# An LSTM step on one core: f and o of half 0 in one PSUM bank, a cell scan of three elements, and another order of waits and products

## What was changed

- Banks: `fo_ps[q]` takes the place of `f_ps` and `o_ps`; it has f of both halves and o of half 0 for one block parity. f of half 0 opens it with the start flag. `zero_forget`, `f_zeroed` and its waits are gone, and so are waits of the x products for `forget_ready`. o of half 0 now waits for `forget_ready`, as it writes the bank that the sigmoid of f reads. One bank becomes a spare for set-up.
- Waits: `kept` waits for `forget_ready` alone. `cell` of half 0 names `kept_ready` first and `ig_ready[0]` second; `cell` of half 1 names `ig_ready[1]` alone.
- The scan: records of three elements (`SLOTS` = 3, 24 elements a scan), multiply then add. g lies in one row's slot 2, i's tanh in the other row's slot 1, f·c in that row's slot 2; one activation still writes both through `gates_of`.
- The order of products: f's four of k = 0, i and g of half 0 (four), f's four of k = 1, two more `hi` of i and g, two `lo` of f, two `low_weight`, two `lo` of f: f is done with the 20th. Then four `lo` of half 0 (24th), all twelve of half 1 (36th), and o.

```
-        SLOTS = 4
+        SLOTS = 3
...
-        f_ps = pb("f_ps", [P, 2 * KC, BT, N])
-        o_ps = [pb(f"o_ps{q}", [P, 4, BT, N]) for q in range(2)]
+        fo_ps = [pb(f"fo_ps{q}", [P, 4, BT, N]) for q in range(2)]
+        spare_ps = pb("spare_ps", [P, 512])
...
+        def gates_of(scan, h):
+
+            flat = scan[:, h].rearrange("p d s -> p (d s)")
+            first, apart = SLOTS - 1, SLOTS * N - 1
+            return flat[:, first:first + 2 * apart].rearrange("p (g x) -> p g x", g=2)[:, :, 0:SLOTS * (N - 1) + 1:SLOTS]
...
-                    nc.scalar.activation(slot(scan_in[r][:, h], 2), ig_ps[q][h][:, 0:2, s, :], ACT.Tanh,
+                    nc.scalar.activation(gates_of(scan_in[r], h), ig_ps[q][h][:, 0:2, s, :], ACT.Tanh,
...
                 dve.wait_ge(forget_ready, t + 1)
-                if t > 0:
-                    for h in HALVES:
-                        dve.wait_ge(c_ready[h], t)
-                nc.vector.tensor_tensor(slot(scan_in[r][:, :, 0], 3), forget[r][:], slot(cells[r][:], 3),
+                nc.vector.tensor_tensor(slot(scan_in[r][:, :, 1], 2), forget[r][:], slot(cells[r][:], 2),
                                         ALU.mult).then_inc(kept_ready, 1)
...
+                if h == 0:
+                    dve.wait_ge(kept_ready, t + 1)
                 dve.wait_ge(ig_ready[h], t + 1)
-                dve.wait_ge(kept_ready, t + 1)
                 nc.vector.tensor_tensor_scan(cells[1 - r][:, h], scan_in[r][:, h, 0], scan_in[r][:, h, 1], 0.0,
-                                             ALU.add, ALU.mult).then_inc(c_ready[h], 1)
+                                             ALU.mult, ALU.add).then_inc(c_ready[h], 1)
...
-                if 0 < n < NB - 1 and s < 4:
-                    zero_forget(n + 1, s)
...
-                return gate == I or (gate == O and h == 0)
+                return gate == I or (gate == F and h == 0)
...
-                    if CHUNKS[s // KC][1] == F or s >= BT // 2 and CHUNKS[s - BT // 2][1] == F:
-                        pe.wait_ge(forget_ready, n * BT + s + 1)
...
-                if 0 < n < NB - 1 and 0 < s <= 4:
-                    pe.wait_ge(f_zeroed, 4 * (n - 1) + s)
                 pe.wait_ge(hi_made[0], t)
...
-                pe.wait_ge(ig_ready[1], t)
-                if first:
-                    pe.wait_ge(ig_rescaled[1], 1)
-                for gate in (G, I):
-                    hi(gate, 1, 0)
...
                 for h in HALVES:
                     hi(F, h, 1)
                     low_weight(F, h, 1)
-                hi(G, 0, 1)
+                for gate in (G, I):
+                    hi(gate, 0, 1)
                 pe.wait_ge(lo_made[0], t)
                 for h in HALVES:
                     lo(F, h, 0)
+                for gate in (G, I):
+                    low_weight(gate, 0, 1)
                 pe.wait_ge(lo_made[1], t)
                 lo(F, 0, 1)
                 lo(F, 1, 1).then_inc(f_summed, 1)
 
-                hi(I, 0, 1)
-                for gate in (G, I):
-                    low_weight(gate, 0, 1)
                 for gate in (G, I):
                     lo(gate, 0, 0)
                 lo(G, 0, 1)
                 lo(I, 0, 1).then_inc(ig_summed[0], 1)
 
-                for gate in (G, I):
-                    low_weight(gate, 1, 0)
-                for gate in (G, I):
-                    hi(gate, 1, 1)
-                for gate in (G, I):
-                    low_weight(gate, 1, 1)
+                pe.wait_ge(ig_ready[1], t)
+                for k in range(KC):
+                    for gate in (G, I):
+                        hi(gate, 1, k)
+                    for gate in (G, I):
+                        low_weight(gate, 1, k)
...
                 for h in HALVES:
-                    if h == 1:
+                    if h == 0:
+                        pe.wait_ge(forget_ready, t + 1)
+                    else:
                         pe.wait_ge(ig_ready[0], t + 1)
```

More of the change, by code:

```diff
@@ L135, in lstm_modulated_residual @@
         r_ps = side_ps[:, D:D + KC * P]
[L136 to L139, removed]
+        condT_ps = spare_ps[:, 0:KC * N].rearrange("p (k s) -> p k s", k=KC)
+        max_row_ps = spare_ps[0:1, P:2 * P]
+        max_all_ps = spare_ps[:, 2 * P:2 * P + 1]
         x_loaded = [sem(f"x_loaded{q}") for q in range(2)]
@@ L197, in lstm_modulated_residual @@
         kept_ready = sem("kept_ready")
-        f_zeroed = sem("f_zeroed")
         o1_read = sem("o1_read")
@@ L225, in o_at @@
         def o_at(q, h):
-            return o_ps[q][:, 0] if h == 0 else ig_ps[q][0][:, 2]
+            return fo_ps[q][:, KC] if h == 0 else ig_ps[q][0][:, 2]
         def slot(scan, i):
             return scan[..., i:SLOTS * N:SLOTS]
+        def gates_of(scan, h):
+            flat = scan[:, h].rearrange("p d s -> p (d s)")
+            first, apart = SLOTS - 1, SLOTS * N - 1
+            return flat[:, first:first + 2 * apart].rearrange("p (g x) -> p g x", g=2)[:, :, 0:SLOTS * (N - 1) + 1:SLOTS]
         def by_step(rows):
@@ L303, in step @@
                 act.wait_ge(f_summed, t)
-                nc.scalar.activation(forget[r][:], f_ps[:, KC * q:KC * q + KC, s, :], ACT.Sigmoid,
+                nc.scalar.activation(forget[r][:], fo_ps[q][:, 0:KC, s, :], ACT.Sigmoid,
                                      scale=unscale_reg).then_inc(forget_ready, 1)
@@ L315, in step @@
                     act.wait_ge(c_ready[h], t + 1)
-                    nc.scalar.activation(tc[r][h][:], slot(cells[1 - r][:, h], 3), ACT.Tanh,
+                    nc.scalar.activation(tc[r][h][:], slot(cells[1 - r][:, h], 2), ACT.Tanh,
                                          scale=0.5).then_inc(tc_ready[h], 1)
@@ L343, in _ @@
             act.wait_ge(first_f_summed, 1)
-            nc.scalar.activation(forget[0][:], f_ps[:, 0:KC, 0, :], ACT.Sigmoid).then_inc(forget_ready, 1)
-            rescale(f_ps[:, 0:KC]).then_inc(f_rescaled, 1)
-            act.wait_ge(scan_set, 2 * 4)
+            nc.scalar.activation(forget[0][:], fo_ps[0][:, 0:KC, 0, :], ACT.Sigmoid).then_inc(forget_ready, 1)
+            rescale(fo_ps[0][:, 0:KC]).then_inc(f_rescaled, 1)
+            act.wait_ge(scan_set, 2 * 3)
             for h in HALVES:
                 act.wait_ge(first_ig_summed[h], 1)
-                nc.scalar.activation(slot(scan_in[0][:, h], 2), ig_ps[0][h][:, 0:2, 0, :], ACT.Tanh).then_inc(ig_ready[h], 1)
+                nc.scalar.activation(gates_of(scan_in[0], h), ig_ps[0][h][:, 0:2, 0, :], ACT.Tanh).then_inc(ig_ready[h], 1)
                 rescale(ig_ps[0][h][:, 0:2]).then_inc(ig_rescaled[h], 1)
@@ L358, in _ @@
                 act.wait_ge(c_ready[h], 1)
-                nc.scalar.activation(tc[0][h][:], slot(cells[1][:, h], 3), ACT.Tanh, scale=0.5).then_inc(tc_ready[h], 1)
-            rescale(o_ps[0][:, 0:1])
+                nc.scalar.activation(tc[0][h][:], slot(cells[1][:, h], 2), ACT.Tanh, scale=0.5).then_inc(tc_ready[h], 1)
+            rescale(fo_ps[0][:, KC:KC + 1])
             rescale(ig_ps[0][0][:, 2:3]).then_inc(o_rescaled, 1)
@@ L384, in _ @@
                 nc.vector.memset(slot(scan_in[q][:, :, 0], 1), 1.0).then_inc(scan_set, 1)
-                nc.vector.memset(slot(scan_in[q][:, :, 1], 1), 1.0).then_inc(scan_set, 1)
-                nc.vector.memset(slot(scan_in[q][:, :, 1], 3), 1.0).then_inc(scan_set, 1)
+                nc.vector.memset(slot(scan_in[q][:, :, 1], 0), 1.0).then_inc(scan_set, 1)
             dve.wait_ge(condT_ready, 1)
@@ L463, in hidden @@
                                         ALU.mult).then_inc(full_made[h], 1)
[L465 to L469, removed]
             def hidden_lo(t, h):
@@ L675, in gate_at @@
                 block = (0, 3, 1, 2)[gate]
-                to = (ig_ps[q][h][:, 0], ig_ps[q][h][:, 1], f_ps[:, KC * q + h], o_at(q, h))[gate]
+                to = (ig_ps[q][h][:, 1], ig_ps[q][h][:, 0], fo_ps[q][:, h], o_at(q, h))[gate]
                 return to, slice(block * HID + h * P, block * HID + h * P + P), block * KC + h
             def opens_bank(h, gate):
-                return gate == I or (gate == O and h == 0)
+                return gate == I or (gate == F and h == 0)
             CHUNKS = ((0, I), (0, G), (0, F), (1, F), (1, I), (1, G), (0, O), (1, O))
@@ L731, in side @@
                 if n == NB - 1:
-                    warm_up(1, o_ps[0])
+                    warm_up(1, spare_ps)
                 if n + 1 < NB:
@@ L826, in recurrence @@
                 lo(I, 0, 1).then_inc(ig_summed[0], 1)
-                for gate in (G, I):
-                    low_weight(gate, 1, 0)
-                for gate in (G, I):
-                    hi(gate, 1, 1)
-                for gate in (G, I):
-                    low_weight(gate, 1, 1)
+                if first:
+                    pe.wait_ge(ig_rescaled[1], 1)
+                pe.wait_ge(ig_ready[1], t)
[4 more added lines that the diff above has]
+                        low_weight(gate, 1, k)
                 for gate in (G, I):
@@ L837, in recurrence @@
```

(15 more changed lines are left out.)

## The program it belongs to

```
xW = einsum('ntd,dk->ntk', x, Wx) + b
def step(carry, xw_t):
    prev_h, prev_c = carry
    a = xw_t + prev_h @ Wh
    i = sigmoid(a[:, :H]); f = sigmoid(a[:, H:2*H]); o = sigmoid(a[:, 2*H:3*H])
    g = tanh(a[:, 3*H:])
    next_c = f * prev_c + i * g
    next_h = o * tanh(next_c)
x = x + hs                                    # hs: all next_h
ys = cond / sqrt(256)
d = rsqrt(einsum('bi,io->bo', ys * ys, weight * weight) + 1e-8)
x = x + einsum('bsi,io->bso', x * ys[:, None, :], weight) * d[:, None, :]
```

## Where the time went without the edit

| | before |
|---|---|
| device time, median of 3 runs (range) | 524.53 us (524.52 to 525.37) |
| the profiled execution: time, span | 524.57 us, 522.7 us |
| granted TensorE clock over the span | 0.997 |
| TensorE matmuls busy | 484.4 us (93%), 13145 |
| VectorE busy | 348.3 us (67%), 2539 |
| ScalarE busy | 296.7 us (57%), 1869 |
| one recurrent step | 1.94 us, of which 255 follow each other |

### One profiled run, no edit

The page is one execution under the profiler, slowest core; times in us unless marked ns, Lnnn a source line. Parts: engine busy times, 40 slices in busy tenths (PEclk is TensorE's granted clock), DMA queues, the critical chain, the costliest instruction groups (busy, mean ns, idle before and its releaser), DMA issues.

```text
span 522.7 us, 31740 instructions
## 1 busy us (share of the span) xinstructions
PE 484.4 (93%) x13145; PEld 432.9 (83%) x13145; DVE 348.3 (67%) x2539; ACT 296.7 (57%) x1869; POOL 7.3 (1%) x19
## 2 busy tenths in 40 slices
PE   8899999989999899999989999899999999999896
PEld 5888888879888788888889888888888889888775
DVE  6576666666666766666676666766666666666665
ACT  3656565565555556565565655655565565655553
POOL 5000000000000000000000000000000000000000
PEclk9999999999999999999999999999999999999999
DMA  6000000000000000000000000000000000000000
GB/s 212 14 4 4 4 24 4 4 24 4 23 4 23 4 5 24 3 25 4 3 25 4 24 4 21 7 4 24 4 23 4 4 23 4 13 5 14 4 4 23
DMA packets 5664, 8.60 MB, mean 16 GB/s; under 512 B 624, under 2 KB 5008, under 8 KB 5520
## 3 DMA queue, kind: packets, MB, share of 16 engines
q1 hardware_dynamic: 5360, 6.44, 4.2%
q10 hardware_dynamic: 160, 0.14, 0.1%
HBM read 4.48 MB, written 2.10 MB: 13 GB/s over the span
## 4 chain that ended last, share of the span: by engine, by line
PE 69%; ACT 17%; DVE 8%; issue 5%; DVEq 0%
PE ig_ps L771 32%; PE f_ps L771 22%; ACT tc L316 7%; ACT scan_in L308 6%; DVE H_hi L457 6%; ACT so L312 4%; PE f_ps L688 4%; PE o_ps L771 2%; PE side_ps L703 2%; PE ig_ps L688 1%; PE o_ps L688 1%; PE side_ps L668 1%; DVE cells L450 1%; PE side_ps L707 1%; PE o_ps L865 0%
## 5 line engine op out<-in xcount | busy, mean ns | idle before, releaser
L771 PE MATMUL ig_ps<-H_hi,wh_hi 128*128 128x32 f16 x2550 | 264.6, 178 | 0.0
L771 PE MATMUL ig_ps<-H_hi,wh_lo 128*128 128x32 f16 x2550 | 230.8, 176 | 0.0
L771 PE MATMUL ig_ps<-H_lo,wh_hi 128*128 128x32 f16 x2550 | 192.1, 176 | 0.0
L771 PEld LDWEIGHTS ig_ps<-H_hi,wh_hi 128*128 128x128 f16 x2550 | 178.2, 96 | 0.0
L771 PEld LDWEIGHTS ig_ps<-H_hi,wh_lo 128*128 128x128 f16 x2550 | 162.7, 96 | 0.0
L304 ACT ACTIVATE forget<-f_ps 128x16 f32<-128x16 f32 x255 | 46.7, 183 | 192.2 <-PE f_ps L771 192.2
L771 PE MATMUL f_ps<-H_hi,wh_hi 128*128 128x32 f16 x1020 | 118.2, 179 | 31.8 <-DVE H_hi L457 19.8
L771 PEld LDWEIGHTS f_ps<-H_hi,wh_hi 128*128 128x128 f16 x1020 | 73.7, 96 | 79.0 <-DVE H_hi L457 42.0
L771 PEld LDWEIGHTS ig_ps<-H_lo,wh_hi 128*128 128x128 f16 x2550 | 130.8, 96 | 0.0
L442 DVE TENSOR_TENSOR scan_in<-forget,cells 128x16 f32<-128x16 f32 x256 | 49.2, 192 | 107.8 <-ACT forget L304 106.9
L771 PE MATMUL f_ps<-H_hi,wh_lo 128*128 128x32 f16 x1020 | 115.4, 176 | 0.0
(11 more groups left out here) (132 smaller groups left out, 669.6 us busy)
## 6 DMA issues: line engine op xcount, KB each, us to landing
out_dram<-o_sb SPq DMA_DIRECT2D x16, 128.0 KB, 2.3
x_in<-in_x_dram SPq DMA_DIRECT2D x15, 128.0 KB, 3.0
wh_sb<-in_L_cond_Wh_dram SPq DMA_DIRECT2D x2, 512.0 KB, 4.5
wx_sb<-in_L_cond_Wx_dram SPq DMA_DIRECT2D x2, 512.0 KB, 6.1
w_sb<-in_L_cond_weight_dram SPq DMA_DIRECT2D x1, 256.0 KB, 6.6
x_in<-in_x_dram ACTq DMA_DIRECT2D x1, 128.0 KB, 5.3
bias_rows<-in_L_cond_b_dram SPq DMA_DIRECT2D x3, 4.0 KB
cond_sb<-in_cond_dram ACTq DMA_DIRECT2D x1, 8.0 KB
```

The costliest lines, as they stand in the source:

```text
L771: return nc.tensor.matmul(to[:, window, :], w[:, k, cols], part[k][:, s % WIN], start=False, stop=True, skip_group_check=True)
```

## A guess before measuring

The prediction took a chain going round the engines once a step as the bound, not TensorE. It summed 255 × 0.071 = 18.1 plus 3.0 for no zeroing to 21.1 us, so about 503.5 us, range 499.5 to 509.0.

## On the chip

The edit saved 4.6% of the run time.

| | before | after |
|---|---|---|
| device time, median (range), 4 runs each, side by side | 524.81 us (524.52 to 525.37) | 500.83 us (500.08 to 501.10) |
| ratio, 95% interval | | 0.954 [0.9523, 0.9556] |
| profiled execution: time, span | 524.57 us, 522.7 us | 501.10 us, 499.3 us |
| one step of a middle block | 1.94 us, in steps 1 to 4 1.99 us | 1.866 us, all alike |

Faster by 24.0 us, 4.6%; the forecast was 503.5 us with a range of 499.5 to 509.0.

A forecast was written before the change was run, and what follows sets the result against it.

The forecast's parts named there:

- Half 1 as the slower chain: Recurrent step: half 1's H_lo gates f, so the step follows half 1's gain, 0.071 us a step.
- B: Chain through half 1: i,g sums, tanh, scan, tanh of the cell, H_hi, H_lo, gating next f; gains 0.071 us.
- A: Chain through half 0's H_hi, f products, sigmoid of f, f·c, scan, tanh of the cell; gains 0.086 us a step.
- The carried wait: Half 0's scan: naming late kept_ready first saves 0.07 us on A; dropping f_zeroed waits and memsets saves 3.0 us.
- The rival of VectorE's own pause: Scan cannot start until f·c has drained, so wait order changes nothing; 517.5 us, chance 0.07.
- The early tanh: Half 0's i,g tanh must end 0.07 us before f·c; with the new order it ends 0.11 before.
- The scan: Scan of 24 instead of 32 elements: 0.016 us less on each scan, with 8 to 22 ns as range.
- The order of products: TensorE: half 1's i,g sum comes after 16 more products instead of 17; B gains 0.025 us.
- The added wait: o of half 0 waits for forget_ready: 0.03 us lost on TensorE, hidden by 0.03 before the tanh of the cell.
- The rival with the 12 bytes: 12-byte records slow tanh, f·c, scan and tanh of the cell by 50 ns each; 541.7 us, chance 0.03.
- five pairs of steps that stall: Five step pairs stalling 0.28 us a pair, unpredictably placed; with the side work, some 1 us in the range.
- Other edits: c_ready waits of f·c, waits of x products and set-up, long past or before the first step: nothing, ±0.3 us.

The follow-up runs named there:

- The two products on B: Changed kernel with two more 32-column products into the spare bank, behind half 0's last i and g product; 513.55 us, 12.7 more.
- the first run: Kernel before with only the scan's waits changed: half 0 names kept_ready first, half 1 names ig_ready[1] alone; 516.37 us beside 524.44.

## Looking back

### Why the prediction was right, and where it was off

*The bound.* Right: a chain round the engines, not TensorE's 93%. TensorE has the same 12240 recurrent products after, and its busy share rose to 95% only because the span shrank (its busy time fell from 484.4 to 474.2 us).

*Half 1 as the slower chain.* Right, and the step that carries the number: the forecast was 0.071 a step, measured 0.074. The two products on B cost all of their 0.050; splitting f·c, which helps A alone, leaves the step at 1.867.

*The carried wait.* Right: 0.068 on the scan (the pause goes from 35 to 103 ns where the order is undone), and 3.2 us (forecast 3.0) for f_zeroed, whose memsets cost nothing. The rival of VectorE's own pause falls with the same rows. The Trainium skill, VectorE: DVE Perf Modes, section The DRAIN you can't avoid, has the next operation wait until the pipe is empty (one that isn't held back starts earlier), and found that a semaphore costs nothing extra between copies. Here the order of two waits alone moved the scan's start from 0.035 to 0.103 behind f·c, so the measurement decides against a wait that is free.

*The early tanh.* Right, and necessary for the short pause: without the new order the scan starts 0.08 after f·c, though what the time then loses is chain B's product. The lead of 0.07 that it needs is borne out: with a tanh that ends only 0.03 before f·c the scan starts 0.10 after the tanh (the first run).

*The scan.* 0.016 forecast, 208 against 224 measured. The Trainium skill states half throughput (DVE: opcode table, instruction layouts, handler registers and perf-mode slots, section 6, Datapath and trigger behaviour), from which the prediction worked out an estimate of 17 ns; the trace agrees within a nanosecond. That all of it comes from the eight elements fewer, and none from their spacing, is not shown.

*The order of products.* Right: 0.025 forecast; undoing it costs 0.024.

*The added wait.* Hidden, as forecast, but the margin came from the wrong pair: half 1's has 0.06 from o's sigmoid to the tanh, half 0's takes 0.08 (the run with o made later). After the change o's sigmoid starts at 243.19 and the tanh at 243.28, so about 0.01 was left, not 0.03.

*Off, first:* the price of the records. The spacing of 12 bytes was given no gain. It makes the tanh 193 ns instead of 200, on B, and f·c 183 instead of 192, on A, so half 1 drifts to 0.19 behind, 0.022 more than before, where I said 0.015 or less. On B this 0.007 to 0.008 is nearly all given back: the tanh of the cell of half 1, which no longer queues behind o's sigmoid, takes 213 ns instead of 206. What is left of it, and a nanosecond or less each in the product and the scan, are B's 0.003 to 0.004 beyond the forecast, about 0.9 us. The rival with the 12 bytes had the sign wrong.

*Off, second:* the pauses. I counted "five pairs of steps that stall, 0.28 a pair, unpredictably placed" as some 1 us either way. They are fixed in the program, and were gone: 1.7 us. "Other edits" were put at nothing, ±0.3; the waits for c_ready alone proved to be worth 0.6 us in the kernel before and 0.9 in the changed one, mostly by the pauses. The two account for the distance: 503.5 − 0.9 − 1.7 = 500.9, measured 500.83. That they meet so closely is luck: against the spans' 23.4 the sum 21.1 + 0.9 + 1.7 = 23.7 is 0.3 too much, as the 15 steps of block 0 gave 0.8 us and not 15 × 0.074 = 1.1.

### What to carry to other kernels

Where a chain of short handovers sets the time, look at which of an instruction's waits comes last, and name that one first if the instruction carries only the first; a pause twice as long as its neighbours, in a row of equal handovers, is the sign. Then ask whether the wait in front is early enough (here 0.07), and reorder the producer if it isn't. With two chains that meet in every step, price both: what is saved on the one that isn't late only becomes drift.

### What the runs showed that was not expected

A wait instruction on VectorE that never waits can still cost time: one more in a step brought 3 long steps and 0.9 us back, and 9 appeared when one arithmetic and one wait instruction were added. By the traces it matters whether a scan comes to stand at number 63 or 64 in a row of 128 VectorE instructions. Spacing the records by 12 instead of 16 bytes makes the operations that write them (f·c also reads them) shorter, by 7 ns on ScalarE (193 against 199 to 200) and 8 to 9 ns on VectorE (183 against 191 to 192), of 16 elements each.
